# Re-placing the projections, the FFN visits and the quantisation inside the eight steps of an attention pair

### What is the reference?

```python
# x: (4, 1024, 128); Q, K, V: (64, 128, 16)
h = _layernorm(x, axis=-1) * (1 + ca) + sa
att = jnp.einsum('bhcq,bhCq->bhcC', q, k) / d_query
att = jnp.where(causal, att, -jnp.inf)
p = jax.nn.softmax(att, axis=-1)
y = jnp.einsum('bhcC,bhCv->bhcv', p, v)
z = jnp.einsum('dvh,bhcv->bcd', W, y) * (math.sqrt(d_embed / d_value) / num_heads)
x = x + ga * z
h = _layernorm(x, axis=-1) * (1 + cb) + sb
# fp4_linear(x, w): both rounded: scale = max|block of 16| / 6, nearest of 0, .5, 1, 1.5, 2, 3, 4, 6
gate = fp4_linear(h, w_gate)          # 352 wide
y = fp4_linear(h, w_up)
x = x + gb * fp4_linear(jax.nn.silu(gate) * y, w_down)
```

### Which lines change?

The next pair's last projection (m = 5, the second half of the values) moves from step 3 to step 2. The FFN visits move up by a step or by a place within one, so that turning the rows follows the scores of step 0, and the down projection comes in step 6 in place of 7. The quantisation of the hidden tile starts in step 2, and that of the next rows is spread over steps 5, 6 and 7. The reciprocal sums are turned in step 1 through spare columns of bank 7, no longer in bank 3 in step 2. GpSimd scales in four instructions per pair, not two.

```diff
--- before.py
+++ after.py
@@ -537,7 +537,7 @@
         TAKEN_BY_SCALAR = (0, 2, 4)
 
 
-        AHEAD = {0: (0, 1), 1: (2, 3), 2: (4,), 3: (5,)}
+        AHEAD = {0: (0, 1), 1: (2, 3), 2: (4, 5)}
         AHEAD_BANKS = (1, 3)
 
         def take_projection(eng, n, parity, m, frm):
@@ -677,7 +677,7 @@
                 sp.wait_ge(a["inv_sb"], ONE + n + 1)
                 sp.dma_start(inv_dram[ds(n, 1)].rearrange("o u q -> (o u) q"), inv_T[0:2 * TB, :]).then_inc(a["bc_out"], 16)
                 sp.wait_ge(a["bc_out"], ONE + 16 * n + 16)
-                sp.wait_ge(a["scaled"], ONE + 2 * n)
+                sp.wait_ge(a["scaled"], ONE + 4 * n)
                 for hh in range(2):
                     sp.dma_start(scale_y[hh * AD:(hh + 1) * AD, :].rearrange("v (t q) -> v t q", q=P),
                                  inv_dram[ds(n, 1)].rearrange("o (t h) q -> o h t q", h=2)[:, hh].broadcast_to([AD, TB, P])).then_inc(a["bc"], 16)
@@ -791,9 +791,10 @@
 
                 for p in range(AP):
                     pool.wait_ge(a["bc"], ONE + 32 * (AP * b + p + 1))
-                    for half in range(2):
-                        cols = slice(half * GW, (half + 1) * GW)
-                        pool.wait_ge(a["y"], ONE + 2 * (AP * b + p) + half + 1)
+                    for part in range(4):
+                        cols = slice(part * GW // 2, (part + 1) * GW // 2)
+                        if part % 2 == 0:
+                            pool.wait_ge(a["y"], ONE + 2 * (AP * b + p) + part // 2 + 1)
                         pool.tensor_tensor(yT[:, p, cols], yT[:, p, cols], scale_y[:, cols], ALU.mult).then_inc(a["scaled"], 1)
 
             def feed_rows(b):
@@ -959,10 +960,17 @@
 
                 def pair(n, p, parity, prev, next_turn, tile):
                     for step in range(TB):
+                        if tile is not None and not first:
+                            if step == 0:
+                                take_rows_tile(TB * (b - 1) + tile)
+                        if prev and step == 2:
+                            take_inverses(n - 1, FFN_BANK)
                         if step:
                             take_turned(act, n, step - 1, 0, prev)
                         elif prev:
                             take_turned(act, n - 1, TB - 1, 0, True)
+                        if tile is not None and not first and step == 6:
+                            take_hidden_tile(TB * (b - 1) + tile)
                         for hh in range(2):
                             u = 2 * step + hh
                             act.wait_ge(a["max"], ONE + 2 * TB * n + u + 1)
@@ -975,18 +983,10 @@
                             for m in AHEAD.get(step, ()):
                                 if m in TAKEN_BY_SCALAR:
                                     take_projection(act, n + 1, 1 - parity, m, AHEAD_BANKS[m % 2])
-                        if prev and step == 2:
-                            take_inverses(n - 1, AHEAD_BANKS[1])
                         if step == GT + 1:
                             take_y(n, p, 0)
-                        if tile is not None and not first:
-                            m = TB * (b - 1) + tile
-                            if step == 0:
-                                take_rows_tile(m)
-                            if step == 1:
-                                tanh_tile(m)
-                            if step == 7:
-                                take_hidden_tile(m)
+                        if tile is not None and not first and step == 0:
+                            tanh_tile(TB * (b - 1) + tile)
                     if next_turn is None:
                         take_turned(act, n, TB - 1, 0, True)
                         if next_b is not None:
@@ -1000,7 +1000,7 @@
 
                     act.wait_ge(a["inv_T"], ONE + n + 1)
                     act.wait_ge(a["bc_out"], ONE + 16 * n)
-                    act.activation(inv_T[0:2 * TB, :], bank(frm)[0:2 * TB, 0:P], ACT.Copy).then_inc(a["inv_sb"], 1)
+                    act.activation(inv_T[0:2 * TB, :], bank(frm)[0:2 * TB, 3 * P:4 * P], ACT.Copy).then_inc(a["inv_sb"], 1)
 
                 def modulate(b):
                     for g in range(NG):
@@ -1335,14 +1335,12 @@
                         pe.wait_ge(a[name + "_sb"], ONE + 2 * n + g + 1)
                     else:
                         pe.wait_ge(a["max"], ONE + 2 * TB * (n - 1))
-                    if m == 5:
-                        pe.wait_ge(a["inv_sb"], ONE + n - 1)
                     project(n, turn, parity, m, AHEAD_BANKS[m % 2])
 
                 def turn_inverses(n, to):
 
                     pe.wait_ge(a["inv"], ONE + n + 1)
-                    pe.transpose(bank(to)[0:2 * TB, 0:P], inv_den, ident).then_inc(a["inv_T"], 1)
+                    pe.transpose(bank(to)[0:2 * TB, 3 * P:4 * P], inv_den, ident).then_inc(a["inv_T"], 1)
 
                 def scores_of(n, parity, i, prev, next_turn):
 
@@ -1357,11 +1355,8 @@
 
                         if i or prev:
                             pe.wait_ge(a["max"], ONE + 2 * TB * n + 2 * (i - 1) + hh + 1)
-                        if i == GT and hh == 0:
-                            if next_turn is not None:
-                                pe.wait_ge(a["v_sb"], ONE + 2 * n + 4)
-                            else:
-                                pe.wait_ge(a["inv_sb"], ONE + n)
+                        if i == GT and hh == 0 and next_turn is not None:
+                            pe.wait_ge(a["v_sb"], ONE + 2 * n + 4)
                         for at in range(0, (i + 1) * P, GW):
                             w = min(GW, (i + 1) * P - at)
                             last = pe.matmul(bank(2 * hh + at // GW)[:, 0:w], q_pair[head, parity, i * P:(i + 1) * P], k_pair[head, parity, at:at + w],
@@ -1409,6 +1404,8 @@
                 def pair(n, p, parity, prev, next_turn, tile):
                     for step in range(TB):
                         scores_of(n, parity, step, prev, next_turn)
+                        if step == 0 and tile is not None and not first:
+                            turn_rows_tile(TB * (b - 1) + tile)
                         if step == 0 and prev:
                             turn_probs(n - 1, TB - 1, 0, True)
                             values_of(n - 1, 1 - parity, TB - 2)
@@ -1423,22 +1420,18 @@
                         if next_turn is not None:
                             for m in AHEAD.get(step, ()):
                                 project_next(n + 1, AP // 2 * b + next_turn, 1 - parity, m)
-                        if prev and step == 2:
-                            if next_turn is not None:
-                                pe.wait_ge(a["k_sb"], ONE + 2 * n + 4)
-                            turn_inverses(n - 1, AHEAD_BANKS[1])
                         if tile is not None and not first:
                             m = TB * (b - 1) + tile
                             if step == 0:
-                                turn_rows_tile(m)
+                                gate_tile(m)
                             if step == 1:
-                                gate_tile(m)
-                            if step == 2:
                                 up_tile(m)
+                            if step == 5:
+                                turn_hidden_tile(m)
                             if step == 6:
-                                turn_hidden_tile(m)
-                            if step == 7:
                                 down_tile(m)
+                        if prev and step == 1:
+                            turn_inverses(n - 1, FFN_BANK)
                     if next_turn is None:
                         turn_probs(n, TB - 1, 0, True)
                         values_of(n, parity, TB - 2)
@@ -1514,7 +1507,7 @@
                             turn_hidden_tile(m)
                         if p == 7:
                             down_tile(m)
-                    pe.wait_ge(a["scaled"], ONE + 2 * AP * b + 2 * p + 2)
+                    pe.wait_ge(a["scaled"], ONE + 4 * AP * b + 4 * p + 4)
                     for t in range(TB):
                         last = pe.matmul(bank(t // GT)[:, t % GT * P:(t % GT + 1) * P], yT[:, p, t * P:(t + 1) * P], w_z[:, p, :],
                                          start=(p == 0 and t % GT == 0), stop=(p == AP - 1), skip_group_check=True)
@@ -1796,6 +1789,8 @@
                         elif prev:
                             take_turned(dve, n - 1, TB - 1, 1, True)
                             invert(n - 1, 1 - parity)
+                        if tile is not None and not first and step == 1:
+                            gate_tile(TB * (b - 1) + tile)
                         if next_turn is not None:
                             for m in AHEAD.get(step, ()):
                                 if m not in TAKEN_BY_SCALAR:
@@ -1807,18 +1802,19 @@
                         if tile is not None and not first:
                             m = TB * (b - 1) + tile
                             if step == 2:
```

(17 more changed lines are left out.)

### Where does the old version spend its time?

The page is one execution under the profiler, slowest core; times in us unless marked ns, Lnnn a source line. Parts: engine busy times, 40 slices in busy tenths (PEclk is TensorE's granted clock), DMA queues, the critical chain, the costliest instruction groups (busy, mean ns, idle before and its releaser), DMA issues.

```text
span 2122.5 us, 42127 instructions
## 1 busy us (share of the span) xinstructions
PE 1843.8 (87%) x13137; PEld 1108.8 (52%) x13137; DVE 1299.2 (61%) x3135; ACT 1067.7 (50%) x2212; POOL 279.2 (13%) x283
## 2 busy tenths in 40 slices
PE   6888732999999899999999998899999899999954
PEld 3555521222222466667666666666666665666643
DVE  5777697234343556566677667476676556766756
ACT  2333211788887456564555555255555445555511
POOL 3444432000000000000200000200000020000020
PEclk9999865899999899999999999999999999999977
DMA  3000079789894110001010010100100101000000
GB/s 108 1 0 0 12 118 158 97 106 112 101 113 45 32 23 20 22 19 29 2 29 15 14 28 15 26 15 15 28 14 14 25 15 27 17 14 20 22 21 10
DMA packets 79139, 79.68 MB, mean 38 GB/s; under 512 B 5929, under 2 KB 59693, under 8 KB 78878
## 3 DMA queue, kind: packets, MB, share of 16 engines
q1 hardware_dynamic: 79005, 78.09, 23.1%
HBM read 70.06 MB, written 7.60 MB: 37 GB/s over the span
## 4 chain that ended last, share of the span: by engine, by line
PE 68%; issue 13%; DVE 8%; ACT 5%; DMA 2%; POOL 2%; SPq 1%; DVEq 1%; ACTq 0%; POOLq 0%; PEldq 0%
PE banks L1367 15%; PE banks L1405 13%; PE banks L1383 12%; PE banks L1324 5%; PE banks L1234 5%; PE banks L1243 5%; PE banks L1327 3%; PE banks L1519 3%; ACT arena L970 2%; ACT arena L930 2%; DMA parts_dram<-arena 2%; PE banks L1266 1%; DVE arena L553 1%; PE banks L1489 1%; PE banks L1478 1%
## 5 line engine op out<-in xcount | busy, mean ns | idle before, releaser
L1779 DVE CUSTOM_DVE_ANT_0 arena<-banks,mod_rows 128x640 f32<-128x640 f32 (+7 forms) x512 | 369.7, 755 | 210.0 <-PE banks L1367 164.3
L970 ACT ACTIVATE arena<-arena 128x640 f32<-128x640 f32 (+7 forms) x512 | 392.4, 769 | 94.9 <-DVE arena L1779 91.7
L1367 PE MATMUL banks<-arena 64*128 64x512 f32 (+3 forms) x1536 | 345.2, 519 | 45.5 <-DVE arena L553 24.3
L1405 PE MATMUL banks<-const,arena 128*128 128x128 f32 x2304 | 363.8, 285 | 2.0 <-ACT arena L970 0.9
L531 ACT ACTIVATE arena<-banks 128x512 f32<-128x512 f32 (+3 forms) x384 | 174.5, 489 | 368.4 <-PE banks L1405 368.3
L1405 PEld LDWEIGHTS banks<-const,arena 128*128 128x128 f32 x2304 | 246.1, 141 | 158.9 <-issue 137.1
L1383 PE MATMUL banks<-arena 128*64 128x128 f32 x4608 | 308.1, 278 | 2.6 <-DVE arena L533 2.0
L930 ACT ACTIVATE arena<-banks 128x1024 f32<-128x1024 f32 x256 | 248.2, 1021 | 54.8 <-PE banks L1234 51.5
L533 DVE COPY arena<-banks 128x512 f32<-128x512 f32 (+3 forms) x384 | 202.0, 554 | 117.9 <-PE banks L1405 115.2
L1383 PEld LDWEIGHTS banks<-arena 128*64 128x64 f32 x4608 | 246.6, 136 | 44.6 <-issue 42.1
L1367 PEld LDWEIGHTS banks<-arena 64*128 64x128 f32 x1536 | 155.5, 186 | 182.5 <-issue 131.1
(11 more groups left out here) (189 smaller groups left out, 2028.6 us busy)
## 6 DMA issues: line engine op xcount, KB each, us to landing
arena<-wT_dram SPq DMA_DIRECT2D x128, 256.0 KB, 18.2
mod_rows<-inv_dram SPq DMA_DIRECT2D x64, 256.0 KB, 4.2
arena<-in_qkv SPq DMA_DIRECT2D x34, 192.0 KB, 4.0
arena<-parts_dram SPq DMA_DIRECT2D x48, 128.0 KB, 5.6
parts_dram<-arena SPq DMA_DIRECT2D x8, 384.0 KB, 9.0
x<-in_x SPq DMA_DIRECT2D x4, 512.0 KB, 8.7
wT_dram<-arena SPq DMA_DIRECT2D x8, 256.0 KB, 5.1
arena<-in_r_const SPq DMA_DIRECT2D x1, 1536.0 KB, 6.6
```

The costliest lines, as they stand in the source:

```text
L970: act.activation(row, row, ACT.Exp, bias=neg_max[:, u:u + 1], scale=-1.0, accum_out=denom[:, parity, u:u + 1]).then_inc(a["exp"], 1)
L1367: last = pe.matmul(bank(2 * hh + at // GW)[:, 0:w], q_pair[head, parity, i * P:(i + 1) * P], k_pair[head, parity, at:at + w], start=True, ...
L1405: last = pe.transpose(bank(turn_bank(i, hh, q))[:, kk % GT * P:(kk % GT + 1) * P], probs[:, 2 * (i % 2) + hh, kk * P:(kk + 1) * P], ident)
L1779: dve.tensor_tensor_reduce(out=probs[:, 2 * (step % 2) + hh, 0:w], in0=banks[:, 2 * hh:2 * hh + 2, :].rearrange("p n t -> p (n t)")[:, 0:w ...
```

### What were the times without the change?

| | before |
|---|---|
| median of 3 runs | 2122.55 us (2120.17 to 2123.64) |
| the profiled execution | 2124.31 us, span 2122.5 us |
| PE busy | 1843.8 us (87%) |
| DVE busy | 1299.2 us (61%) |
| ACT busy | 1067.7 us (50%) |
| POOL busy | 279.2 us (13%) |
| granted TensorE clock, mean | 0.946 of full speed |
| attention with the FFN tiles of batches 1 to 3 | about 1350 to 2030 us |

### What was predicted before the run?

TensorE, executing in order and busy over nine tenths of the attention stage, was taken to bound the kernel. 2122.5 - 48 + 37 gave 2111 us, or 2108 with part of the stall overlapped; range 2088 to 2128.

### Faster or slower?

New time over old: 1.0137, so slower.

| | before | after |
|---|---|---|
| median, 4 runs each | 2121.36 us | 2151.01 us (2148.97 to 2154.13) |
| profiled execution, span | 2122.5 us | 2147.2 us |
| PE busy | 1843.8 us | 1853.6 us (86%) |
| DVE busy | 1299.2 us | 1299.8 us (61%) |
| POOL busy | 279.2 us | 297.5 us (14%) |

The changed kernel is slower: 1.0137 times the time before, 95% interval 1.0124 to 1.0150, or 29.7 us. In the profiled executions it is 24.7 us.

What follows compares the result with a forecast made beforehand.

Steps and rivals of the forecast that it cites:

- Half of the wait for the maximum goes: The scores' wait for VectorE's row maximum, 12.8 us, often behind the 352-wide quantisation, was expected to be half removed.
- The down projection in step 6 and projection 5 in step 2 remove their waits: The down projection's wait for ScalarE's copy (23.6 us) and step 4 scores' wait for projection 5's copy (18.2 us) go entirely.
- The early turn stalls 1.9 us a pair: Turning next rows after step 0's scores waits for VectorE's rounding and gate product: 1.9 us a pair, 34 to 40 us.
- GpSimd's quarters count nothing: GpSimd's quarters end on no path that TensorE waits for in these rows, so nothing was counted for them.
- The strongest way to slower: Hidden tile, scaling, wide rounding ahead of steps 3 to 5 maxima: 1 us more a pair, plus stall, about 2136 us.

### Why was the prediction wrong?

The forecast was 2108 us, faster with a chance of 0.73, in a range of 2088 to 2128. Measured were 2151.0 against 2121.4 us, slower by 1.37%.

**The main cause** of the slower kernel is the early turn of the quantised rows. Directly behind the scores of step 0 TensorE meets VectorE while it still rounds those rows and forms the update's gate product. It stood 2.1 us in 18 of 21 pairs and 1.4 us in the others, 42.4 us in all, and at eight of those waits its granted clock fell to 1.2 GHz for 3.4 us. With the turn alone put back behind the transposes the kernel took 2103.8 us, 47 us less and faster than before the change.

The difference of the two traces closes. Gained: 24.3 us at the copy of projection 5 and 23.6 at the down projection. Lost: 42.4 at the turn, 20.5 at the maximum (12.8 to 33.3), and half of 20.5 us more at the lower clock, 10.2. The sum is 25.2 us, and the spans differ by 24.7. Against the forecast's sum of 2111 us the span of 2147.2 is 36 us more: the maximum makes 27 of them, the clock 10 and the turn 5, and the pairs of the first batch give 6 back.

- **Half of the wait for the maximum goes, 6 us:** this is the step that failed, and the largest error of the sum. The wait was 12.8 us and grew by 20.5. The forecast reckoned with the wide quantisation leaving the maxima's way by moving a step forward, but did not lay out the shortened step 3. There the hidden tile's product and scale now stand ahead of the maximum, and TensorE, relieved of the projection that had hidden VectorE's work, comes earlier: in the 21 pairs with an FFN tile the scores of step 4 wait 15.8 us for it, and before they waited for no maximum. The wait that the wide quantisation causes did not go either: it moved from the scores of step 6 to those of step 5, and the two together went from 9.9 to 13.0 us. Step 3 should have fallen from 4.44 to the 2.60 us of a plain pair, and fell to 3.51; step 4 rose from 3.36 to 4.43. With the hidden tile's work put back by a step as well, the kernel took 2089.0 us, 15 less than with the turn alone put back, and the whole wait for the maximum was 11.2 us.
- **The down projection in step 6 and projection 5 in step 2 remove their waits, 23.6 and 18.2 us:** both waits went. For the down projection it was ScalarE's copy ahead of the exponentials that did it: with the product back in step 7 and the copy ahead there was no wait either. For projection 5 the seven pairs of the first batch won 0.9 us each as well, 24.3 us in all, since the 18.2 had been read from 950 us on only. In the pairs with an FFN tile the wait for the copy, 15.8 us, came back as the wait for the maximum just named. Nor could this move be had alone: with only projection 5 moved in the kernel before, the time was 2123.5 us, because its copy stood ahead of the gate product on VectorE and the up projection waited 24.8 us.
- **The early turn stalls 1.9 us a pair, 34 to 40 us:** the mechanism and nearly the size were right (42.4 us). What was missing is the clock, for which the forecast had no term. With 1.9 us of useless products put into the wait, the kernel took 2139.9 us, 11 us less, with no fall of the clock at the turn. The trace before had no such wait in every pair.
- **GpSimd's quarters count nothing:** wrong, but not to the kernel's harm. With two instructions a pair in place of four, the changed kernel took 2170.8 us, 20 more. VectorE's exponent mask took 1.18 us in the mean and not 0.68, ahead of the maximum of step 4, and the wait for the maximum grew by 9.4 us. Some 10 us more lie in 20.5 us more at the lower clock; their share was not isolated. The trace before had the sign of this: one wide instruction there took 1.35 us beside GpSimd, a like one 0.52 without.
- **The strongest way to slower, 2136 us:** it was named as the wait for the maximum growing by 1 us a pair with the full new stall, terms that add up to 2139. That is what happened (20.5 us over 21 pairs), and 10 us of clock came on top. The chance of 0.15 was too low for a mechanism of which both halves could be read from the trace before.

### What carries over to other kernels?

When an engine that executes in order bounds the kernel, a visit moved up is worth its old wait less the wait at its new place: read when its producer ends, and keep independent work between the two. A step from which work is taken shows the next engine's queue behind it, so the wait to forecast is that of the shortened step, with the other engine's work laid out in it. A short repeated wait can also cost granted clock, as it did here at 8 of 18, and long GpSimd instructions can cost VectorE time next to them (1.29 us in place of 0.34); both are worth a look at every wait or overlap that a reordering makes.

### What did the runs show of the hardware?

- At 8 of 18 waits of 2.1 us of TensorE, in an otherwise busy stretch, the granted clock fell to 1.2 GHz for 3.4 us, and 28 products there took 3.19 us in place of 1.75. Three waits of 1.4 us had none, and with 1.9 us of products in the wait there were none.
- VectorE was held beside GpSimd's `tensor_tensor`. An instruction with one SBUF input took 0.34 us alone, 0.75 beside quarters of 0.82 us and 1.29 beside halves of 1.39 us. One with two inputs took 0.51 to 0.53 us alone and 1.07 to 1.58 in 18 of 20 places beside halves. Four short GpSimd instructions took longer than two long ones (3.3 against 2.8 us a pair), and the kernel was 20 us faster with them.
- At the loop turns of batches 1 and 2 in the kernel before, VectorE's first instruction came 3.05 to 3.36 us after the last one before it; at a loop turn of batch 3 it was 0.52 us. Why they differ stays open. TensorE's waits for the copy that follows were 2.0 us in all.
